# A graph layer on one core: the tail of the second product in native fp32 instead of high and low halves

## The diff under test

The ten native tiles become all 160: ScalarE and VectorE make no halves of the tail's tiles or of its own rows, a tile's slot in the ring is free when its matmuls are done, and TensorE does one native matmul for each of a tile's four parts. The buffers of the halves go; the others keep their number. The core of the diff:

```diff
-NATIVE = 10
@@ sync
-                    if tn - RT < NATIVE:
-                        sp.wait_ge(tile_done, tn - RT + 1)
-                    else:
-                        sp.wait_ge(th_ready, tn - RT - NATIVE + 1)
-                        sp.wait_ge(tl_ready, tn - RT - NATIVE + 1)
+                    sp.wait_ge(tile_done, tn - RT + 1)
@@ scalar
-            def high_tile(tn):
-                act.wait_ge(t_loaded[tn % RT], 16 * (tn // RT) + 16)
-                if tn >= NATIVE + 2:
-                    act.wait_ge(tile_done, tn - 1)
-                act.activation(tH[:, tn % 2], ringT[:, tn % RT], ACT.Copy).then_inc(th_ready, 1)
...
-            act.wait_ge(top_found, T - 1)
-            high_rows(0, slice(0, RAW - BLK))
             similar(NB - 1)
...
-            act.wait_ge(raw_scaled, 1)
-            high_rows(1, slice(RAW - BLK, RAW))
-            for tn in range(NATIVE, TAIL):
-                high_tile(tn)
+            for tn in range(TAIL):
                 for t in nbrs_at(tn):
                     scale_nbr(t)
@@ vector
-            def low_tile(tn):
-                dve.wait_ge(th_ready, tn - NATIVE + 1)
-                if tn >= NATIVE + 2:
-                    dve.wait_ge(tile_done, tn - 1)
-                dve.tensor_tensor(tL[:, tn % 2], ringT[:, tn % RT], tH[:, tn % 2].bitcast(F32),
-                                  ALU.subtract).then_inc(tl_ready, 1)
...
-            for tn in range(NATIVE, TAIL):
-                low_tile(tn)
+            for tn in range(TAIL):
                 for g in closed_at(tn - 3):
                     add_tail(g)
@@ tensor, tail_tile
-                    if tn < NATIVE:
-                        last = pe.matmul(dst, raw[:, u], ringT[:, tn % RT, cols], start=u == 0, stop=end)
-                        continue
-                    pe.matmul(dst, ownH[:, u], tH[:, tn % 2, cols], start=u == 0, stop=False)
-                    pe.matmul(dst, ownH[:, u], tL[:, tn % 2, cols], start=False, stop=False)
-                    last = pe.matmul(dst, ownL[:, u], tH[:, tn % 2, cols], start=False, stop=end)
+                    last = pe.matmul(tail_bank[g % BK], raw[:, u0 + r], ringT[:, tn % RT, r * W:(r + 1) * W],
+                                     start=u0 + r == 0, stop=u0 + r == RAW - 1 and not nbrs_after)
```

More of the change, by code:

```diff
@@ L53, in gnn_kernel @@
     TAIL = C * OWN
-    assert NATIVE == OWN
     ctx = ExitStack()
@@ L83, in gnn_kernel @@
         searched.close()
-        ownH = sb("ownH", [P, RAW, D], F32R)
         nbr = sb("nbr", [P, NE, TOP, D])
-        ownL = sb("ownL", [P, RAW, D], F32R)
         ot = sb("ot", [P, 4, W])
         xr = sb("xr", [P, 4, JT, D])
+        sb("unused_v", [P, 2 * N - 3 * 4 * W])
         h_all = v[:, 0:N].rearrange("p (t d) -> p t d", d=D)
@@ L123, in gnn_kernel @@
         ringT = sb("ringT", [P, RT, TW], F32, tail)
-        tH = sb("tH", [P, 2, TW], F32R, tail)
-        tL = sb("tL", [P, 2, TW], F32R, tail)
         tail.close()
@@ L197, in gnn_kernel @@
         raw_stored = sem("raw_stored")
-        ownh_ready = sem("ownh_ready")
-        ownl_ready = sem("ownl_ready")
         t_loaded = [sem(f"t_loaded{i}") for i in range(RT)]
-        th_ready = sem("th_ready")
-        tl_ready = sem("tl_ready")
         tile_done = sem("tile_done")
@@ L501, in _ @@
                             high(i + LEAD)
-            def high_rows(part, own):
-                act.wait_ge(raw_loaded[part], 16)
-                act.activation(ownH[:, own], raw[:, own], ACT.Copy).then_inc(ownh_ready, 1)
-            def high_tile(tn):
-                act.wait_ge(t_loaded[tn % RT], 16 * (tn // RT) + 16)
-                if tn >= NATIVE + 2:
-                    act.wait_ge(tile_done, tn - 1)
-                act.activation(tH[:, tn % 2], ringT[:, tn % RT], ACT.Copy).then_inc(th_ready, 1)
             def scale_nbr(t):
@@ L848, in finish @@
                 last.then_inc(o_made, 1)
-            half = (RAW - BLK) // 2
-            low_rows(slice(0, half), 1)
             degrees(NB - 1)
-            low_rows(slice(half, RAW - BLK), 1)
             degree_refine(NB - 1)
-            low_rows(slice(RAW - BLK, RAW), 2)
-            for tn in range(NATIVE, TAIL):
-                low_tile(tn)
+            for tn in range(TAIL):
                 for g in closed_at(tn - 3):
@@ L983, in tail_tile @@
                     pe.wait_ge(acc_added, SMALL + max(g - BK + 1, 0))
-                if tn < NATIVE:
[L985 to L996, removed]
+                pe.wait_ge(t_loaded[tn % RT], 16 * (tn // RT) + 16)
+                if tn == 0:
+                    pe.wait_ge(raw_loaded[0], 16)
+                if u0 == RAW - BLK:
+                    pe.wait_ge(raw_scaled, 1)
                 nbrs_after = turn_place[JT * g + JT - 1] >= OWN * g + OWN - 1
                 for r in range(JT):
[L999 to L1002, removed]
-                        last = pe.matmul(dst, raw[:, u], ringT[:, tn % RT, cols], start=u == 0, stop=end)
-                        continue
-                    pe.matmul(dst, ownH[:, u], tH[:, tn % 2, cols], start=u == 0, stop=False)
-                    pe.matmul(dst, ownH[:, u], tL[:, tn % 2, cols], start=False, stop=False)
-                    last = pe.matmul(dst, ownL[:, u], tH[:, tn % 2, cols], start=False, stop=end)
+                    last = pe.matmul(tail_bank[g % BK], raw[:, u0 + r], ringT[:, tn % RT, r * W:(r + 1) * W],
+                                     start=u0 + r == 0, stop=u0 + r == RAW - 1 and not nbrs_after)
                 last.then_inc(tile_done, 1)
```

## The program it belongs to

```python
def _lap_mul(A, x):
    d = 1.0 / jnp.sqrt(jnp.sum(A, axis=-1))
    return d[:, None] * (A @ (d[:, None] * x))
z = _lap_mul(A, x) @ W1 + b1
z = jax.nn.leaky_relu(z, negative_slope=0.1)
sq = jnp.sum(z * z, axis=-1)
d2 = sq[:, None] + sq[None, :] - 2.0 * (z @ z.T)
S = jnp.exp(-jnp.sqrt(jnp.maximum(d2, 0.0) + 1e-10) / (2.0 * sigma))
ranks = jnp.argsort(jnp.argsort(-S, axis=-1), axis=-1)
A2 = jnp.where(ranks < k, S, 0.0) + A          # k = 4
out = _lap_mul(A2, x) @ W2 + b2
```

## Where the time went without the edit

| | |
|---|---|
| time, median of 3 runs (us) | 3143.44 (3132.86 to 3145.37) |
| the profiled execution's own time (us) | 3147.75 |
| its span in the profile (us) | 3145.8 |
| mean granted clock of TensorE | 0.944 |
| TensorE matmuls busy | 2710.7 us (86%) |
| VectorE busy | 2190.5 us (70%) |
| ScalarE busy | 1256.9 us (40%) |
| GpSimd busy | 1008.9 us (32%) |
| bytes moved | 727.29 MB |

### Its profile

The page is one execution under the profiler, slowest core; times in us unless marked ns, Lnnn a source line. Parts: engine busy times, 40 slices in busy tenths (PEclk is TensorE's granted clock), DMA queues, the critical chain, the costliest instruction groups (busy, mean ns, idle before and its releaser), DMA issues.

```text
span 3145.8 us, 27962 instructions
## 1 busy us (share of the span) xinstructions
PE 2710.7 (86%) x10280; PEld 1730.8 (55%) x10280; DVE 2190.5 (70%) x1113; ACT 1256.9 (40%) x1871; POOL 1008.9 (32%) x726
## 2 busy tenths in 40 slices
PE   0246799999999998989999999999998788887766
PEld 0123344544444444656777777777776466665554
DVE  7889988670210001999999999999999465665544
ACT  1111100000100001455667666667665365555544
POOL 0000000000000000004555555555554488887543
PEclk9667899999999999899999999999999899999988
DMA  9999999886788884002333333333333887877765
GB/s 404 422 421 422 422 418 397 325 303 238 263 292 294 294 294 149 1 4 84 109 115 107 120 113 106 116 112 114 104 111 107 309 312 293 301 292 284 272 217 188
DMA packets 154168, 727.29 MB, mean 231 GB/s; under 512 B 20624, under 2 KB 21008, under 8 KB 83376
## 3 DMA queue, kind: packets, MB, share of 16 engines
q1 hardware_dynamic: 139392, 687.93, 58.5%
q0 software_dynamic: 12944, 33.18, 3.1%
q10 hardware_dynamic: 1696, 4.39, 0.4%
HBM read 712.77 MB, written 12.58 MB: 231 GB/s over the span
## 4 chain that ended last, share of the span: by engine, by line
PE 32%; POOL 12%; issue 4%; DMA 3%; ACT 2%; DVE 2%; SPq 0%; ACTq 0%; POOLq 0%; DVEq 0%
POOL nbr L648 10%; PE zz L973 7%; PE zz L974 6%; PE zz L975 6%; PE ab L951 3%; PE zz L968 3%; PE ab L952 3%; PE ab L953 3%; DVE tL L828 1%; DMA nbr<-hs_dram,I 1%; ACT tH L511 1%; DMA xr<-x_in 1%; PE zz L1003 1%; POOL xr L639 1%; POOL itL L585 1%
## 5 line engine op out<-in xcount | busy, mean ns | idle before, releaser
L446 ACT ACTIVATE v<-zz 128x1024 f32<-128x1024 f32 x512 | 524.4, 1026 | 434.2 <-PE zz L975 392.9
L585 POOL TENSOR_TENSOR itL<-ringS,itH 128x512 fp32r<-128x512 f32 x384 | 494.0, 1294 | 366.6 <-ACT itH L453 364.9
L770 DVE MAX8 top<-v 128x8 f32<-128x8192 f32 x64 | 555.8, 8685 | 20.9 <-ACT v L446 20.9
L828 DVE TENSOR_TENSOR tL<-ringT,tH 128x2048 fp32r<-128x2048 f32 x150 | 352.4, 2352 | 295.0 <-ACT tH L511 295.0
L776 DVE FIND_INDEX8 idx<-top,v 128x8 uint32<-128x8192 f32 x64 | 555.9, 8685 | 0.0
L648 POOL DMA_INDIRECT nbr<-hs_dram,I x256 | 445.4, 1740 | 89.3 <-issue 78.5
L928 PE MATMUL ab<-v 128*128 128x512 f32 x1088 | 472.0, 592 | 0.0
L973 PE MATMUL zz<-zTH 128*128 128x512 f32 x1024 | 438.2, 428 | 0.0
L974 PE MATMUL zz<-zTL,zTH 128*128 128x512 f32 x1024 | 408.3, 399 | 0.0
L975 PE MATMUL zz<-zTH,zTL 128*128 128x512 f32 x1024 | 407.0, 397 | 0.0
L879 PE MATMUL ab<-ring,v 128*128 128x512 f32 x608 | 279.2, 619 | 117.8 <-DMA ring<-adj_in 60.1
(11 more groups left out here) (121 smaller groups left out, 2946.2 us busy)
## 6 DMA issues: line engine op xcount, KB each, us to landing
v<-adj_in SPq DMA_DIRECT2D x264, 1024.0 KB, 4.9
ringT<-adj_in SPq DMA_DIRECT2D x160, 1024.0 KB, 5.5
ring<-adj_in SPq DMA_DIRECT2D x128, 1024.0 KB, 13.7
ringS<-adj_in SPq DMA_DIRECT2D x384, 256.0 KB, 3.0
v<-x_in ACTq DMA_DIRECT2D x8, 512.0 KB, 8.2
h_dram<-v POOLq DMA_DIRECT2D x8, 512.0 KB, 8.2
nbr<-hs_dram,I POOLq DMA_INDIRECT x256, 5.6
xr<-x_in SPq DMA_DIRECT2D x16, 256.0 KB, 5.2
```

What stands on the lines that cost most here:

```text
L446: act.activation(v[:, (t % 2) * N + p * ZP:(t % 2) * N + (p + 1) * ZP], zz[(t * NP + p) % 3][:, :], ACT.Copy).then_inc(v_copied, 1)
L585: pool.tensor_tensor(itL[:, i % HL], ringS[:, i % RS], itH[:, i % HL].bitcast(F32), ALU.subtract).then_inc(lo_ready, 1)
L770: dve.max(top8[:, t % BLK], v[:, (t % 2) * N:(t % 2 + 1) * N]).then_inc(maxed, 1)
L828: dve.tensor_tensor(tL[:, tn % 2], ringT[:, tn % RT], tH[:, tn % 2].bitcast(F32), ALU.subtract).then_inc(tl_ready, 1)
```

## Measured

The edit saved 1.7% of the run time.

The kernel with the native tail took 3084.98 us (median of four, 3082.65 to 3089.87), beside 3140.57 for the kernel before (median of four): a ratio of 0.9827, 95% interval 0.9802 to 0.9853. The forecast was 3069, so the direction held and the gain was 55.6 us where 74.4 had been expected (from 3143.44). The span of the profiled execution fell from 3145.8 to 3088.1 us.

The account below looks back on a forecast made before the run. After the change TensorE should bound the tail: tiles 555, plus 2.4, turns 38 and closing products 19 make 614 us from 2452.03, so 3066; with end work and profile offset, 3069 us, 8 times in 10 between 3052 and 3095.

Parts of the forecast that it names:

- What bounds the tail now is a ring of dependences: Before the change, a tail tile waits for VectorE's low half (2352 ns), itself waiting for ScalarE's high half; two buffers each.
- the second brake: In the tail before the change: 256 gathers on GpSimd, mean 1740 ns, in step with VectorE's subtractions.
- TensorE should be the bound: In the tail after the change: TensorE's own work sets the time, 614 us in all.
- 3.47 us a tile, 0.60 a turn and 1.2 a closing product: TensorE's tail work: 160 tiles make 555 us, 64 turns of neighbours 38, sixteen closing products an estimated 19.
- The forecast sum: TensorE's tail after the change: tiles 555, plus 2.4, turns 38 and closing products 19, 614 us from 2452.03.
- Gathers should shorten and come in time: GpSimd's gathers in the tail, as ScalarE keeps only the neighbours and VectorE little; no size given.
- The loads come too late: Tail loads, requested only as slots free, leave TensorE idle and its clock lower: 241 GB/s, 4.35 us a tile, near 3210.

## Looking back

### Why the prediction was right in its direction and too large in its size

**What made the kernel faster.** Not the native product by itself, but the gathers of neighbours on GpSimd, which VectorE's subtractions of the low halves had held up. With the halves gone a gather's mean fell from 1740 to 952 ns. With the product left native and 150 subtractions put back on VectorE as idle work, timed in pairs nearly as the halves had timed them, the gathers were back at 1745 ns and the kernel at 3148.3 us, the time of the kernel before (ratio 1.0016, interval 0.9998 to 1.0034): the gain of 55.6 us was gone. Evenly spaced they gave 1459 ns and 3111.9 us; a search for maxima that kept VectorE as busy gave 953 ns and 3083.2 us. The other way round, the split kernel with all its halves but nearly no gathers took 3069.5 us. The native product has a small share of its own, which shows only where no neighbour is late: there its tail took 595.7 us, with the rows of x loaded earlier, against 607.6 of the split tail without gathers.

The cause agrees with a rule of the Trainium skill ("SBUF — State Buffer", section "Who interferes with whom"; SBUF is the memory on the chip that the engines work on): a VectorE instruction with two inputs in SBUF contends with a GpSimd instruction that reads SBUF, and one with a single input, outside the two-port modes, does not. The traces agree for the subtraction (1745 ns a gather) and the maxima (953 ns); the gathers here read their row numbers from SBUF. That the second input is the reason is not shown by these runs, as the subtraction also writes far more than the search (128x2048 against 128x8).

**"What bounds the tail now is a ring of dependences", the gathers being the second brake: the wrong order.** The waits of TensorE for low halves, 112 us in the profile, looked like the cost. But a tile that waits for a half and then needs three short matmuls takes nearly as long as one native tile: 7.41 us for two split tiles and a turn (the transposes of one set of neighbours) early in the tail, 7.31 native. The ring's own price was 0.1 us in two tiles. The chain that ended last (the work followed back from the last instruction, at each step to what released it) names, on the page of the kernel before, the gathers (line L648) with 10% of the span and the low halves (L828) with 1%:

```profile
POOL nbr L648 10%; PE zz L973 7%; PE zz L974 6%; PE zz L975 6%; PE ab L951 3%; PE zz L968 3%; PE ab L952 3%; PE ab L953 3%; DVE tL L828 1%; DMA nbr<-hs_dram,I 1%; ACT tH L511 1%; DMA xr<-x_in 1%; PE zz L1003 1%; POOL xr L639 1%; POOL itL L585 1%
```

The stretch that shows the true bound was the one from 2605 to 2900 us, where GpSimd was busy 250 of 295 us. What its gathers cost it beside the subtractions stands in its timeline a little earlier, in the kernel before (start, duration, line, what):

```profile
2508.06 2.73 POOL L648 DMA_INDIRECT nbr<-hs_dram,I  x1 [0.30 <-issue]
2511.09 2.81 POOL L648 DMA_INDIRECT nbr<-hs_dram,I  x1 [0.30 <-issue]
2514.21 0.95 POOL L648 DMA_INDIRECT nbr<-hs_dram,I  x1 [0.30 <-issue]
2515.47 2.77 POOL L648 DMA_INDIRECT nbr<-hs_dram,I  x1 [0.30 <-issue]
```

Three gathers and their gaps took 7.41 us (2508.06 to 2515.47), so the four of a turn took about 9.9; but a turn was due every 2.2 tiles, some 8.1 us at the ring's pace. So the four buffers of neighbours emptied, and GpSimd set the pace. Part of this looked like waits for halves: ScalarE, which scales the neighbours and makes the high halves in one order, waited 73 us for gathers in the tail. Without gathers TensorE's waits for low halves fell from 112 to 84 us, and those for neighbours from 25 to none.

The forecast of 3069 us did not suffer by the wrong order, as its sum holds only TensorE's own work, with every wait at nothing. That was in part luck: one edit took away both brakes.

**"TensorE should be the bound", by 3.47 us a tile, 0.60 a turn and 1.2 a closing product: right up to 2900 us, and each term a little large.** They measured 3.435, 0.44 and 0.89 (2919.06 to 2919.95, a group's product with W2), since records of TensorE overlap and a record's length is more than its share. The forecast sum was 614 us; with the measured terms it is 594, and with the rows of x loaded ten tiles earlier, so that nothing waited, the tail took 595.7.

**"Gathers should shorten and come in time": the step that failed, in its second half.** They shortened. But from 2900 us on, TensorE waited 22.3 us for neighbours, for which the sum had no term, and its granted clock was 0.88 between 2950 and 3050 us. The reason is the order of GpSimd's program: the addition of the bias to a group's rows of x stands ahead of the next group's gathers, and these rows were loaded late. Loading them ten tiles earlier took these waits to zero and the kernel to 3053.6 us, 31.4 less. In the two tails it is 31.6 us (627.3 against 595.7): the 22.3 of waits, and some 8 by which the products and turns behind the long waits took more than elsewhere (an estimate from their rows: 11.94 us for 10.46, 6.09 for 3.60, 12.14 for some 10.0, and four turns 1.12 for 0.60). Less the 18 us by which the terms were too large, 13 are left, by which the tail exceeded its forecast (627.3 against 614). The rest is the tail's start, 2457.1 instead of 2452.0 us; in the eight profiles it lies between 2450.2 and 2463.8. So the forecast came within 16 us partly by luck: the terms too large hid more than half of the missing wait.

This wait was not new: moving the load in the split kernel alone brought 3140.8 down to 3102.7. It stood in the chain of waits of before, as a load of x (xr<-x_in) followed by a bias addition (xr L639) ahead of gathers, and had been passed over.

**"The loads come too late" was the forecast's way to the other side: it did not happen.** In the new kernel the late 242 GB/s were an effect of TensorE's waits: without them the stream held 324 GB/s from 2900 to 3000 us. The 241 GB/s of the old kernel, on which the fear was built, stood beside the same kind of waits; with the rows of x loaded earlier it carried 282 in that window.

### What to carry to other kernels

An engine that is busy beside the one you change can carry the whole gain: look for instructions of one form with two durations (here gathers of 0.95 and 2.8 us), and ask what runs beside the long ones. To tell a cheaper computation from a lost neighbour, put the removed work back as idle work with the same timing, and one of another form as a control. Read the chain that ended last before the totals of waits: here it named the gathers ahead of the halves. And read an in-order queue for what stands ahead of the urgent work; moving one small load ten tiles earlier was worth 31 us in the new kernel and 38 in the old.

### What the runs showed of the hardware that was not expected

The same 150 subtractions cost the gathers differently by their spacing alone: evenly spaced a gather took 1459 ns in the mean, in pairs 0.65 us apart 1745 ns. What counts is which starts first. In the kernel before, 119 of 256 gathers started within a subtraction, and every one of them ended 0.82 to 0.84 us after its end; the 59 that started ahead of one and ran into it took 0.95 to 0.97 us, like those that met none. With the even spacing 16 gathers that started less than 0.05 us after a subtraction kept 0.95 us too.

After a wait of TensorE of 6.63 us, four transposes took 1.12 us instead of 0.60, as at the lower of the clock's two levels (1.2 against 2.4 GHz), and the next three tiles 11.94 us instead of 10.46; the granted clock was 0.88 on the mean of that stretch and 1.00 in the one before. By these rows the three long waits (6.63, 5.52 and 4.58 us) cost somewhat more than their idle time.
